# Two layers of convolution and experts: the first layer's sends of tokens, with and without stops for landing

### Which function is being tuned?

```python
    x = x + _L0_conv_ref(_ln_c(x), ...)                 # gate, Gaussian mixing, local attention
    t = _to_tokens(x)
    t = t + _L0_ffn_ref(_ln_t(t), Wg, W1, W2, W3, b3)   # 8 experts, 2 per token, F = 384
    x = _from_tokens(t, x)
    x = x + _L1_conv_ref(_ln_c(x), codebook, bias)      # 7 x 7 depthwise
    t = _to_tokens(x)
    t = t + _L1_ffn_ref(_ln_t(t), ...)                  # 8 experts with a capacity, F = 512
    return _from_tokens(t, x)

    # _L0_ffn_ref
    top_logits, top_idx = jax.lax.top_k(jnp.einsum('bsd,de->bse', x, Wg), 2)
    top_w = jax.nn.softmax(top_logits, axis=-1)
    C = jnp.sum(jax.nn.one_hot(top_idx, 8) * top_w[..., None], axis=-2)
    h = jnp.einsum('bsd,edf->bsef', x, W1)
    g = jnp.einsum('bsd,edf->bsef', x, W3) + b3
    out = jnp.einsum('bse,bsef,efd->bsd', C, jax.nn.silu(h) * g, W2)
```

### Which lines change?

The function `burst` goes, and with it the stop after every six sends (three blocks, `BURST`). The 96 sends of group one are issued one behind the other, and so are the 18 of group two that follow; each still waits for the landing of the send eight before it. The waits ahead of each batch, for the fills of `slots` and for the group's slots, stay as they are, and so does the number, order and size of the sends.

```diff
-BURST = 3
 IN_BURSTS = 9
@@
-            def burst(r, first, blocks):
-
-                for n in range(first, first + blocks):
-                    for k in range(2):
-                        send(r, n, k)
-                last = SENT[r] - 2 * G_BLOCKS[r] + 2 * (first + blocks) - 1
-                for j in range(last - 2 * blocks + 1, last + 1):
-                    pool.wait_ge(sem(f"sent{j % SENDS_AHEAD}"), 16 * (j // SENDS_AHEAD + 1))
-
             pool.wait_ge(sem("fill_out0"), 16 * 3)
             pool.wait_ge(sem("taps_made"), 1)
             pool.wait_ge(sem("slots_ready"), 1)
-            for n in range(0, G_BLOCKS[0], BURST):
-                burst(0, n, BURST)
+            for n in range(G_BLOCKS[0]):
+                for k in range(2):
+                    send(0, n, k)
             pool.wait_ge(sem("fill_out1"), 16 * 4)
             pool.wait_ge(sem("slots_ready"), 2)
-            for n in range(0, IN_BURSTS, BURST):
-                burst(1, n, BURST)
+            for n in range(IN_BURSTS):
+                for k in range(2):
+                    send(1, n, k)
```

### What did one profiled run look like?

One profiled execution on the slowest core, in us unless ns is written; L12 is line 12 of the kernel. 1 busy time (PEld: TensorE's weight loads), 2 busy tenths in 40 slices (PEclk: granted clock), 3 DMA queues, 4 the chain that ended last, 5 costly groups with the idle time before them and its releaser, 6 DMA issues.

```text
span 2047.2 us, 35942 instructions
## 1 busy us (share of the span) xinstructions
PE 1710.9 (84%) x10285; PEld 1472.7 (72%) x10285; DVE 1187.6 (58%) x4520; ACT 782.9 (38%) x1711; POOL 897.2 (44%) x939
## 2 busy tenths in 40 slices
PE   6898898889689998999999982887297888888844
PEld 5787787778578997999998872886295655555532
DVE  4477578677347544677768875568893111111158
ACT  4323333233234443555555542003295333333312
POOL 3000001445467777777754451000005777777720
PEclk7999999999899999999999996998598988898965
DMA  4267545764568875666666645652201222222168
GB/s 143 66 116 112 110 89 111 150 123 99 138 162 201 211 203 152 200 205 206 209 183 186 191 123 143 134 116 87 86 2 36 66 64 65 64 64 64 54 223 285
DMA packets 263910, 268.42 MB, mean 131 GB/s; under 512 B 69460, under 2 KB 232079, under 8 KB 262588
## 3 DMA queue, kind: packets, MB, share of 16 engines
q1 hardware_dynamic: 201532, 198.41, 38.4%
q0 software_dynamic: 28416, 55.89, 9.2%
q10 hardware_dynamic: 33792, 12.06, 2.2%
HBM read 167.37 MB, written 89.67 MB: 126 GB/s over the span
## 4 chain that ended last, share of the span: by engine, by line
PE 36%; POOL 21%; DVE 17%; issue 14%; DMA 7%; DVEq 2%; ACT 2%; SPq 0%; POOLq 0%; ACTq 0%
POOL arena L708 7%; POOL results L722 7%; PE tp L908 5%; PE zp L766 5%; POOL slots L637 5%; DMA slots<-arena 4%; PE gp L1087 4%; PE tp L918 3%; PE gp L930 3%; PE zp L930 3%; PE zp L918 2%; PE tp L846 2%; DVE arena L1718 1%; POOL results L676 1%; DVE arena L1924 1%
## 5 line engine op out<-in xcount | busy, mean ns | idle before, releaser
L637 POOL DMA_INDIRECT slots<-arena x256 | 255.5, 998 | 483.3 <-issue 405.4
L676 POOL DMA_INDIRECT results<-arena x304 | 304.8, 1002 | 161.7 <-issue 81.3
L708 POOL DMA_INDIRECT arena<-table,arena x160 | 153.2, 958 | 347.8 <-DVE arena L1880 299.4
L766 PE MATMUL zp<-arena 128*128 128x256 f32 x1024 | 237.8, 386 | 10.3 <-ACT arena L1142 10.0
L908 PE MATMUL tp<-arena 128*128 128x256 f32 x912 | 222.1, 380 | 1.1 <-DMA arena<-in_L_ffn_b 1.1
L766 PEld LDWEIGHTS zp<-arena 128*128 128x128 f32 x1024 | 194.8, 194 | 37.9 <-ACT arena L1142 11.7
L1718 DVE SCALAR_TENSOR_TENSOR arena<-tp,arena 128x256 f32<-128x256 f32 x304 | 134.8, 480 | 115.6 <-PE tp L918 88.4
L1229 ACT ACTIVATE arena<-tp 128x512 f32<-128x512 f32 x152 | 90.9, 598 | 267.5 <-PE tp L908 265.2
L1342 ACT ACTIVATE arena<-tp,arena 128x512 f32<-128x512 f32 x160 | 109.9, 687 | 189.7 <-PE tp L1071 189.7
L1905 DVE TENSOR_TENSOR arena<-zp,arena 128x512 f32<-128x512 f32 x40 | 27.7, 691 | 266.2 <-PE zp L1058 266.2
L722 POOL DMA_INDIRECT results<-arena x160 | 156.9, 980 | 50.6 <-issue 48.1
(11 more groups left out here) (289 smaller groups left out, 3164.8 us busy)
## 6 DMA issues: line engine op xcount, KB each, us to landing
arena<-in_L_ffn_W SPq DMA_DIRECT2D x304, 192.0 KB
arena<-results SPq DMA_DIRECT2D x56, 512.0 KB, 5.0
arena<-slots SPq DMA_DIRECT2D x152, 134.0 KB
arena<-taps SPq DMA_DIRECT2D x64, 224.0 KB, 4.6
table<-arena SPq DMA_DIRECT2D x4, 2144.0 KB
arena<-in_x SPq DMA_DIRECT2D x8, 1024.0 KB, 10.7
arena<-arena SPq DMA_DIRECT2D x128, 64.0 KB
arena<-in_x SPq DMA_DIRECT2D x16, 512.0 KB, 12.5
```

What stands on the lines that cost most here:

```text
L637: g.indirect_dma_start(slots[r], bass.IndirectOffsetOnAxis(ap=slot[:, k, blk:blk + 1].bitcast(U32), axis=0), rows[:, blk, :], None, bounds ...
L676: g.indirect_dma_start(results, bass.IndirectOffsetOnAxis(ap=row_at[:, q:q + 1].bitcast(U32), axis=0), y_tiles[:, q, :], None, bounds_chec ...
L708: g.indirect_dma_start(quad_in[m][:, q, :], None, table, bass.IndirectOffsetOnAxis(ap=token_at[:, tile:tile + 1].bitcast(U32), axis=0)).th ...
L766: t.matmul(dst, wg[:, j, k, :], xs[c][:, :, k, 0:P], start=(k == 0), stop=False)
```

### How long did it take before?

| what | us |
|---|---|
| median of 3 runs | 2049.52 |
| lowest and highest run | 2042.66, 2050.0 |
| span of the profiled execution, first to last instruction | 2047.2 |
| TensorE busy (matmul) | 1710.9 (84% of the span) |
| VectorE (DVE) busy | 1187.6 (58%) |
| GpSimd (POOL) busy | 897.2 (44%) |
| ScalarE (ACT) busy | 782.9 (38%) |
| sends, line L637: busy, idle before them | 255.5, 483.3 |

### Faster or slower?

New time over old: 0.9903, so faster.

The kernel with the change takes 2027.09 us (median of 4 runs, 2025.6 to 2027.71), the kernel before 2049.33 us (median of 4, 2042.66 to 2050.0): 22.2 us less, ratio 0.9903, 95% interval 0.9881 to 0.9924. The forecast was 2031 us, range 2017 to 2044.

The account below looks back on a forecast made before the run. The prediction took GpSimd's sends to bound the kernel where the change acts. Group one ends 19 us earlier and what follows shifts as a whole: 2049.5 - 19 = 2030.5, so 2031 us, range 2017 to 2044.

Parts of the forecast that it names:

- the sends lose 82 us to stops, and with eight in flight most of that goes: GpSimd's 114 sends: 82 of 229 us are mostly landing stops; only those of 11 us leave one or two us each.
- TensorE no longer stands for the first tiles, and its first pair starts near 540 us: TensorE before the first expert tiles: its 16.5 us stand goes, first pair starting near 540 instead of 556.3 us.
- the second group's slots are known near 528 us, the 18 sends end near 552 us, and GpSimd's stores begin 25 us earlier: GpSimd's second batch: slots known near 528 us, 18 sends end near 552 us, result stores 25 us earlier.
- the end of group one moves by the later of two, TensorE's 16.5 us and GpSimd's 25 us, so by 16 to 25 us, say 19: End of group one: moves with the later of TensorE's work (16.5 us) and GpSimd's stream (25 us), taken as 19 us.
- The way to the other side: transfers of the image pipeline held up by 30 us: Image pipeline's small transfers wait behind up to eight sends, 10 us in each of three visits, giving 2061 us; slower: 0.07.

### Why was the prediction right in its time and wrong in one step?

**The main cause.** GpSimd issues sends and stores of results with at most 0.32 us between two of them from the first store to the last send that group two waits for: 225.9 us before (580.11 to 805.97 us) and 225.5 us after (558.12 to 783.58 us). (The profile's chain of waits runs for part of this time over TensorE's products, which keep nearly the same pace; but in this stream no wait is longer than the usual step between two issues.) The head of this stream moved 22.0 us earlier. 6.5 us of that is the earlier start of the second batch (538.92 to 532.38 us), and 15.4 us are stops inside it: from its first send to the first store it took 41.2 us with stops and 25.7 us without. 2.2 of the 6.5 us were there at the first send (348.12 and 345.95 us), ahead of anything the change touches; the six traces put that send between 344.2 and 348.2 us, so this is scatter between executions. From the first send to the first store it took 232.0 us before and 212.2 us after, so by these two traces the change itself is worth some 20 us. Group two's first tiles came 22.3 us earlier, and all that follows shifted with them: the span ended 21.2 us earlier, and the medians of the runs lie 22.2 us apart.

Further runs bear this out. With only the second batch freed, TensorE still stood 17.3 us for its first tiles, and the kernel took 2035.05 us against 2046.54 us in runs of the kernel before beside it. With only group one freed, the stand was gone, but the kernel took 2040.4 us. With the whole change and the second batch held until the first results were ready, it took 2043.5 us, although TensorE had started early. In all six traces group two began 231 to 233 us behind the first store, and from that store to the end of the span it took 1467.1 to 1470.4 us.

**Step: the sends lose 82 us to stops, and with eight in flight most of that goes.** Right in the main. The 19 stops add up to 85 us in the trace before (the last of the 114 sends was issued at 569.85 us and not just before 577.1 us, where a stop ended). The 96 sends of group one took 190.8 us up to the start of the next batch and now take 135.2 us to the end of the last issue, against 132 us forecast up to the landing. The remainders at the two long stops were put at one or two us each and measured 5 and 4 us. That cost nothing: GpSimd then stood 51 us for the slots. So of 69 us of stops in group one's sends at most 6.5 us came back on the path (4.4 us without the scatter ahead of the first send), and of 16 us in the second batch 15.4 us. The Trainium skill (DMA: Bandwidth & Descriptors, section "Anatomy of one DMA — SWDGE (gpsimd) path") puts the fixed cost of a DMA from GpSimd at about 2.0 us, most of it the receipt of the write at its target. The traces are near that: the send issued at 783.58 us landed 2.31 us later, and the shortest stop for a landing was 2.18 us, while the same sends without stops were issued every 1.29 us. No run here shows how much of it is the receipt.

**Step: TensorE no longer stands for the first tiles, and its first pair starts near 540 us.** Right: its wait fell from 16.54 to 1.24 us, and the first pair started at 540.60 us.

**Step: the second group's slots are known near 528 us, the 18 sends end near 552 us, and GpSimd's stores begin 25 us earlier.** Right in kind, 3 us too much: the batch started at 532.38 us and was through at 555.2 us, and the stores began 22.0 us earlier. That a landing ended the stop at 538.9 us does not stand in the row cited for it, which names no releaser (`2.43 <-issue`); it fits DVE's row, where the last step on the slots ended at 530.07 us before and at 531.55 us after.

**Step: the end of group one moves by the later of two, TensorE's 16.5 us and GpSimd's 25 us, so by 16 to 25 us, say 19.** This step failed. It took TensorE's work in group one for a block of fixed length that could move only by its own 16.5 us. The block was not fixed: from TensorE's first pair to group two's first tiles it took 255.4 us before and 248.8 us after, because TensorE waited inside it for GpSimd. In the kernel before it waited 6.54 us at the end of the block for the tiles behind the last send, and ahead of that for DVE, which had waited for the landing of a store, as the chain of waits shows (start us, us, what):

```profile
591.94 7.59 DMA results<-arena
...
602.21 1.09 PE tp L938 x8
```

TensorE's timeline has the wait between the two (start us, duration us, what, count, [idle before it, and its releaser]):

```profile
602.21 1.09 PE L938 MATMUL tp<-arena 128*128 128x128 f32 x8 [3.87 <-DVE arena L1718]
```

In a run of the whole change with the first expert tiles loaded late, so that GpSimd was ready ahead of TensorE's first results, it took 241.1 us, of which 4.6 us were still the wait for the tiles behind the last send. TensorE's 15.7 us were therefore no limit, and the end moved by 22.3 us, with GpSimd's stream. That the total came within 4 us of the forecast is luck in part: a cap that did not exist and a shift 3 us too large lay on opposite sides.

**The way to the other side: transfers of the image pipeline held up by 30 us.** It did not come at that size; some 4 us of it may have. Between the same products of its visits beside the sends the pipeline took 186.7 us before (325.38 to 512.11 us) and 191.1 us after (323.05 to 514.15 us). It took 186.7 us too with only the second batch freed, and in the three other runs with group one's sends freed 191.2, 190.4 and 186.3 us. So the longer time came in three of the four kernels without those stops and in neither with them. In the kernel with the change 3.3 of the 4.4 us lie in the first visit, where the granted clock from 348 to 360 us was 0.72 against 1.00 before. The second group's slots come out of this pipeline, so the second batch started later by about as much.

What stays open: whether the sends without stops cost the pipeline these 4 us, as one of the four kernels did without; and whether the stops of 10.5 to 11.5 us come from the fills of the next group's slots alone. The times fit (last section), but no run moved a fill.

### What carries over to other kernels?

A stop for landing in a stream of DMAs costs its length only where the stream is the one that others wait for; add up the stops, then ask at each what the stream would wait for next. Here 69 us of stops in one batch were worth at most 6.5 us, as the next batch had to wait for its slots anyway, and 16 us in the next batch were worth 15.4 us, as everything behind it ran without a gap. Before an engine is booked as a second limit, look in its own row for the waits on the first: it shortens as the first one gets ahead.

### What did the runs show of the hardware?

Three stops before took 10.5 to 11.5 us, all others at most 7.1 us. Each of the three follows one fill of slots, 1876 KB, issued by SyncE, as SyncE's timeline before shows:

```profile
375.32 0.88 SPq L403 DMA_DIRECT2D slots<-arena  x1
...
439.18 0.59 SPq L403 DMA_DIRECT2D slots<-arena  x1
...
499.77 0.59 SPq L403 DMA_DIRECT2D slots<-arena  x1
```

```profile
DMA to landing us min/median/max: 16.8/19.7/22.6
```

The second fence is the line of the fills' own view, over all 17 fills, whose sizes differ. The sends went on at 398.40, 458.37 and 519.32 us, 19 to 23 us behind the issue of a fill, so small transfers issued from another engine seem to have landed only when the fill had; no run moved a fill, so this is not shown. After the change, with up to eight in flight, stops of 5 and of 4 us in sum were left behind the first two of these fills, and the third fell into GpSimd's stand.

TensorE's granted clock was 0.61 from 524.5 to 541.2 us in the kernel before, in which it stood, that is, mostly at the lower of its two levels, and 0.65 in the 5.9 us after it: 16 products that take 3.62 us at the full clock took 5.46 us. After the change the clock was 1.00 in both stretches. The first two lines are before, the last two after:

```profile
524.50:541.20 16.70, 0.16 (x2) 0.10 (x2) 5.28 (x17) 1.41 (x4) 9.86 (x10) 0.61 0.23 69
541.20:547.10 5.90, 5.90 (x19) 4.94 (x20) 0.00 (x0) 0.62 (x2) 3.93 (x4) 0.65 0.86 234
524.50:541.20 16.70, 14.72 (x69) 12.38 (x68) 6.55 (x24) 4.24 (x10) 6.87 (x7) 1.00 0.59 144
541.20:547.10 5.90, 5.90 (x35) 5.23 (x34) 4.04 (x11) 4.19 (x11) 4.50 (x5) 1.00 0.27 85
```

This is the view by stretches: stretch, us, busy us of TensorE's matmuls and weight loads, VectorE, ScalarE and GpSimd, then the granted clock, the DMA share and GB/s. The Trainium skill (TensorE: Matmul & The Clock Gate, Part 1) describes the slow clock as the default that activity releases. The traces agree with that here, with 0.61 in the stand and 1.00 without one; since group one's end waited for GpSimd's stream, the 1.8 us that these products lost did not set it.
